# First cross-attention batch: four of six terms' parts written first, keys loaded and maxima taken chunk by chunk

### What does this kernel compute?

```python
x = x + tanh(g_xattn[0]) * _L0_xattn_ref(_layernorm(x), ctx_1024, ctx_1024, ...)
x = x + tanh(g_ffn[0]) * _L0_ffn_ref(_layernorm(x), ...)
...
q = _proj_heads(query, Wq, bq) * (1.0 / math.sqrt(D))
k = _proj_heads(key, Wk, bk)
v = _proj_heads(value, Wv, bv)
scores = jnp.einsum('bhqd,bhkd->bhqk', q, k)
attn = jax.nn.softmax(scores, axis=-1)
out = jnp.einsum('bhqk,bhkd->bhqd', attn, v)
return out.transpose(0, 2, 1, 3).reshape(B, T, C) @ Wo.T + bo
```

### What does the change do?

All of it holds for the first batch of the cross stage. `write_first` writes the parts of the first four terms for queries and each chunk of keys, and those of the last two terms later; `fill_first` loads half 0 of group 0's stack chunk by chunk, each with a semaphore of its own, and half 1 when all parts are in DRAM. TensorE's maxima of group 0 run chunk by chunk, the first chunk after five of the eight value jobs, the others after the transposes of batch 1. VectorE splits the queries and chunks 0 and 2, GpSimd chunks 1 and 3 (with `prob[3]` as its scratch), after it has set the fixed rows of groups 1 and 2. Chunks 1 to 3 are split into the unused `prob` buffers, so no split waits for a buffer to be written out; the first exponentials wait for those writes instead. Groups 1 to 3 are loaded as before. Waits on semaphores that count splits are renumbered.

```diff
@@ -158,6 +158,8 @@
         self.v_jobs = ([(0, 2), (2, 4), (4, 6), (6, 8), (8, 10), (10, 11), (11, 12), (12, 13)] if cross
                        else [(0, 2), (2, 4)])
         self.splits = 4 + 4 * self.nc
+
+        self.by_dve, self.by_pool = ([-1, 0, 2], [1, 3]) if cross else ([-1, 0], [])
         q, v = [("Q", 0), ("Q", 1)], [("V", i) for i in range(len(self.v_jobs))]
         gates = [] if cross else [("h",), ("lg",), ("gb",), ("coef",)]
         w = [] if cross else [("W", i) for i in range(4)]
@@ -170,7 +172,7 @@
         self.turn = {op: batch for op, batch, _ in here}
         self.plans = {
             "opening": opening,
-            "prologue": w + q + self.k_tiles + v + [("stats",)] + opening + self.maxima(0)
+            "prologue": w + q + self.k_tiles + self.first_maxima(v, opening)
                         + [("MS", 0), ("M", 0)] + self.maxima(1)[:self.early],
             "first": [op for op in mid if self.turn[op] >= 0],
             "mid": mid,
@@ -181,6 +183,32 @@
         self.tiles = Uses(self.plans, ("S", "M", "xT", "aT", "Q", "K", "h", "gb"))
         self.jobs = Uses(self.plans, ("max", "OT", "O", "V", "lg", "W"))
         self.place({op: banks for op, _, banks in here})
+
+    def first_maxima(self, v, opening):
+
+        if not self.cross:
+            return v + [("stats",)] + opening + self.maxima(0)
+        chunks = [[op for op in self.maxima(0) if op[4] == c] for c in range(self.nc)]
+        return v[:5] + [("stats",)] + chunks[0] + v[5:] + opening + sum(chunks[1:], [])
+
+    def first_split(self, c):
+
+
+        if c in self.by_dve:
+            return "dve", 4 * self.by_dve.index(c)
+        return "pool", 4 * self.by_pool.index(c)
+
+    def splits_before(self, b):
+
+        if isinstance(b, int) and b == 0:
+            return 0
+        return b * self.splits - 4 * len(self.by_pool)
+
+    def fills(self, b, g):
+
+
+        apart = FILL_DMAS // 2 if self.cross and g == 0 else 0
+        return b * (FILL_DMAS * 16) + (FILL_DMAS - apart) * 16
     def maxima(self, g):
@@ -365,6 +393,8 @@
         ctx_loaded = sem("ctx_loaded")
         xres_loaded = sem("xres_loaded")
         fill_done = [sem(f"fill_done{g}") for g in range(G)]
+        first_q = sem("first_q")
+        first_k = [sem(f"first_k{c}") for c in range(NC)]
         parts_out = [sem(f"parts_out{i}") for i in range(2)]
         stored = sem("stored")
         ring_full = sem("ring_full")
...
@@ -416,20 +447,34 @@
             per_batch = len([x for x in range(-1, NC) if (x + 1) % 2 == buffer])
             return buffer, here * len(TERMS) * 16, per_batch * len(TERMS) * 16
+        def first_parts(c):
+
+            if c < 1:
+                return parts[c + 1][:]
+            return prob[c - 1][:].rearrange("p a e n -> p (a e n)").bitcast(BF16)[:, 0:3 * CC * 512]\
+                .rearrange("p (s c n) -> p s c n", s=3, c=CC)
+
         def split_parts(eng, past, b, c, number):
             src, made = (qf[:], ("Q", 1)) if c < 0 else (kf[c % 2][:, :, 0:CW[c]], LAST_K[c])
             buffer, here, per_batch = parts_written(c)
-            out = parts[buffer][:, :, :, 0:src.shape[2]]
-            n = b * st.splits + 4 * (c + 1)
-
-            if c >= 1 or not (isinstance(b, int) and b == 0):
+            first = isinstance(b, int) and b == 0
+            out = (first_parts(c) if first else parts[buffer])[:, :, :, 0:src.shape[2]]
+            r, split, n = rest[:, :, 0:src.shape[2]], splits, st.splits_before(b) + 4 * (c + 1)
+            if first:
+                who, n = st.first_split(c)
+                if who == "pool":
+                    split = split_first
+                    r = prob[3][:, 0, :, 0:src.shape[2]]
+            else:
                 eng.wait_ge(parts_out[buffer], b * per_batch + here - len(TERMS) * 16)
                 eng.sem_inc(past, 1)
+                if isinstance(b, int) and b == 1 and c < 0:
+                    eng.wait_ge(splits, st.splits_before(1))
+                    eng.sem_inc(past, 1)
             eng.wait_ge(tile_done, number(made) + 1)
             eng.sem_inc(past, 1)
-            r = rest[:, :, 0:src.shape[2]]
             eng.tensor_copy(out[:, 0], src).then_inc(split, 1)
             eng.wait_ge(split, n + 1)
             eng.sem_inc(past, 1)
...
@@ -515,12 +560,65 @@
                 return tiles.base(b) + (tiles.loc["mid"][("S", g, NK - 1, 1)] + 1 - tiles.per_iter)
+            def write_first(c, slots):
+
+                width = T if c < 0 else CW[c]
+                cols = slice(0, T) if c < 0 else slice(512 * c, 512 * c + CW[c])
+                which, dst = (0, qd) if c < 0 else (1, kd)
+                who, n = st.first_split(c)
+                for part, step in ((0, 1), (1, 3), (2, 4)):
+                    here = [s for s in slots if TERMS[s][which] == part]
+                    if here:
+                        sp.wait_ge(splits if who == "dve" else split_first, n + step)
+                    for s in here:
+                        sp.dma_start(dst[:, s, :, :, cols], first_parts(c)[:, part, :, 0:width])\
+                            .then_inc(parts_out[(c + 1) % 2], 16)
+
+            def landed(pieces):
+
+                buffer = (pieces[-1] + 1) % 2
+                sp.wait_ge(parts_out[buffer], FIRST * 16 * len([c for c in pieces if (c + 1) % 2 == buffer]))
+
+            def fill_first(stack, src, done, cols, half):
+
+                slots, rows = (slice(0, FIRST), 64) if half == 0 else (slice(FIRST, len(TERMS)), 32)
+                for e in range(2):
+                    sp.dma_start(stack[64 * e:64 * e + rows, 0, :, half, cols],
+                                 src[e, slots, :, :, cols].rearrange("s d h n -> (s d) h n")).then_inc(done, 16)
+
+            chunk = lambda c: slice(512 * c, 512 * c + CW[c])
             sp.wait_ge(tile_done, tiles.at("opening", ("xT", 1)) + 1)
             sp.dma_start(xt[:], x_rows[1]).then_inc(x_loaded, 16)
-            for c in range(-1, NC):
-                write_parts(0, c)
-            parts_in_dram(0)
-            for g in range(3):
+            if cross:
+                early, late = range(FIRST), range(FIRST, len(TERMS))
+                write_first(-1, early)
+                write_first(0, early)
+                landed([-1])
+                fill_first(qst, qd, first_q, slice(0, T), 0)
+                write_first(1, early)
+                landed([0])
+                fill_first(kst, kd, first_k[0], chunk(0), 0)
+                write_first(2, early)
+                landed([-1, 1])
+                fill_first(kst, kd, first_k[1], chunk(1), 0)
+                write_first(3, early)
+                landed([0, 2])
+                fill_first(kst, kd, first_k[2], chunk(2), 0)
+                write_first(0, late)
+                write_first(2, late)
+                landed([-1, 1, 3])
+                fill_first(kst, kd, first_k[3], chunk(3), 0)
+                for c in (-1, 1, 3):
+                    write_first(c, late)
+                parts_in_dram(0)
+                sp.wait_ge(rows_set, 2)
+                fill_first(qst, qd, fill_done[0], slice(0, T), 1)
+                fill_first(kst, kd, fill_done[0], slice(0, KEYS), 1)
+            else:
+                for c in range(-1, NC):
+                    write_first(c, range(len(TERMS)))
+                parts_in_dram(0)
+            for g in range(1 if cross else 0, 3):
                 sp.wait_ge(rows_set, 2 * (g + 1))
                 fill(0, g)
@@ -584,7 +682,11 @@
                 if kind == "max":
                     _, g, hp, qt, c = op
-                    pe.wait_ge(fill_done[g], b * (FILL_DMAS * 16) + FILL_DMAS * 16)
+                    if cross and isinstance(b, int) and b == 0 and g == 0:
+                        pe.wait_ge(first_q, 32)
+                        pe.wait_ge(first_k[c], 32)
+                    else:
+                        pe.wait_ge(fill_done[g], st.fills(b, g))
                     several = [qt] if qt is not None else list(range(QT))
                     for i, qt in enumerate(several):
                         for e in range(2):
@@ -645,6 +747,8 @@
                     _, g, kt, hp = op
                     if kt == 0 and hp == 0:
                         pe.wait_ge(tile_done, (tiles.at(where, ("M", g)) if g else tiles.before(where, ("M", 0))) + 1)
+                        if cross and g == 0 and isinstance(b, int) and b == 0:
+                            pe.wait_ge(fill_done[0], st.fills(0, 0))
                     for half in range(2):
                         for e in range(2):
                             r = slice(64 * e, 64 * e + HALF_ROWS[half])
@@ -762,6 +866,10 @@
                     if hp == 0 and not (isinstance(b, int) and b == 0 and s < NPROB):
                         act.wait_ge(pv_done, b * STEPS + s - NPROB + 1)
+                    if cross and hp == 0 and isinstance(b, int) and b == 0 and s < NPROB:
+                        for c in (NC - 2, NC - 1):
```

(32 more changed lines are left out.)

### What does the profiler show before the change?

How to read it: one execution, slowest core, us unless ns; L and a number is a source line. 1 busy time by engine, 2 the same in 40 slices (tenths; PEclk the granted TensorE clock), 3 DMA queues, 4 the chain that set the end, 5 groups by cost and what they waited for, 6 DMA issues and landing times. The chain is left out here.

```text
span 3951.9 us, 93408 instructions
## 1 busy us (share of the span) xinstructions
PE 3744.8 (95%) x27456; PEld 1414.2 (36%) x27456; DVE 3221.2 (82%) x6141; ACT 2799.4 (71%) x5155; POOL 1036.6 (26%) x1419
## 2 busy tenths in 40 slices
PE   4899999999999999999999999998589999999998
PEld 2233333333333333333333333332234444444443
DVE  5888888888888888888888887886278888888885
ACT  1577777777777777777777776777257777777776
POOL 3213122131221312213121231300234444444441
PEclk7899999999999999999999999999789999999999
DMA  6243343344333343343433434320233333333331
GB/s 182 61 107 101 103 97 86 93 107 109 89 97 90 101 116 90 94 100 98 107 100 95 101 86 108 91 54 12 77 109 116 124 115 124 115 123 116 123 111 56
DMA packets 279026, 393.49 MB, mean 100 GB/s; under 512 B 49794, under 2 KB 200834, under 8 KB 278658
## 3 DMA queue, kind: packets, MB, share of 16 engines
q1 hardware_dynamic: 278658, 388.78, 35.6%
HBM read 217.72 MB, written 170.97 MB: 98 GB/s over the span
## 5 line engine op out<-in xcount | busy, mean ns | idle before, releaser
L895 DVE TENSOR_REDUCE cross_mxp<-cross_bank 128x1 f32<-128x512 f32 (+1 forms) x3328 | 2002.6, 664 | 357.4 <-PE cross_bank L592 343.0
L767 ACT ACTIVATE cross_prob<-cross_bank 128x512 f32<-128x512 f32 (+1 forms) x3328 | 1727.4, 603 | 523.3 <-PE cross_bank L651 504.5
L651 PE MATMUL cross_bank<-cross_qst,cross_kst 64*128 64x512 bf16 (+1 forms) x6656 | 909.9, 379 | 9.5 <-ACT cross_prob L767 6.3
L714 PE MATMUL cross_heads<-cross_prob,cross_vp 128*32 128x512 f32 x6656 | 866.3, 605 | 0.5 <-ACT cross_prob L767 0.3
L895 DVE TENSOR_REDUCE expert_mxp<-expert_bank 128x1 f32<-128x512 f32 x1024 | 635.0, 683 | 87.0 <-PE expert_bank L592 78.7
L592 PE MATMUL cross_bank<-cross_kst,cross_qst 64*128 64x512 bf16 (+1 forms) x4096 | 617.3, 338 | 60.0 <-DVE cross_mxp L895 41.4
L767 ACT ACTIVATE expert_prob<-expert_bank 128x512 f32<-128x512 f32 x1024 | 527.9, 611 | 171.3 <-PE expert_bank L651 168.4
L1065 POOL COPY cross_vp<-cross_vs 128x208 f32<-128x208 f32 x256 | 82.2, 367 | 1633.7 <-DVE cross_vs L913 1035.9
L592 PEld LDWEIGHTS cross_bank<-cross_kst,cross_qst 64*128 64x128 bf16 x4096 | 176.6, 94 | 799.4 <-DVE cross_mxp L895 507.2
L651 PEld LDWEIGHTS cross_bank<-cross_qst,cross_kst 64*128 64x128 bf16 (+1 forms) x6656 | 292.4, 96 | 463.5 <-DVE cross_mxp L895 167.9
L651 PE MATMUL expert_bank<-expert_qst,expert_kst 64*128 64x512 bf16 (+1 forms) x2048 | 283.0, 384 | 12.0 <-DVE expert_mxp L895 5.0
(11 more groups left out here) (166 smaller groups left out, 3160.7 us busy)
## 6 DMA issues: line engine op xcount, KB each, us to landing
cross_k<-cross_parts SPq DMA_DIRECT2D x288, 256.0 KB
cross_kst<-cross_k SPq DMA_DIRECT2D x128, 400.2 KB, 6.5
cross_cT<-in_ctxT SPq DMA_DIRECT2D x16, 1601.0 KB, 8.5
cross_kst<-cross_k SPq DMA_DIRECT2D x128, 200.1 KB, 7.5
cross_q<-cross_parts SPq DMA_DIRECT2D x96, 256.0 KB
expert_q<-expert_parts SPq DMA_DIRECT2D x96, 256.0 KB
expert_k<-expert_parts SPq DMA_DIRECT2D x96, 256.0 KB
cross_qst<-cross_q SPq DMA_DIRECT2D x128, 128.0 KB, 3.7
```

The costliest lines, as they stand in the source:

```text
L651: mm = pe.matmul(psum[banks[e]][0:KR[kt], :], kst[r, g, hp, half, 128 * kt:128 * kt + KR[kt]], qst[r, g, hp, half, :], start=(half == 0), ...
L714: mm = pe.matmul(heads[32 * j:32 * j + 32, :], vp[g % 2][0:KR[kt], kt, VW * j:VW * j + 32], prob[s % NPROB][0:KR[kt], hp, e, :], start=(kt ...
L767: act.activation(prob[s % NPROB][0:KR[kt], hp, e, :], psum[banks[e]][0:KR[kt], :], ACT.Exp)\
L895: dve.tensor_reduce(out, seen, AX.X, ALU.max).then_inc(ring_free, 1)
```

### How long did it take before?

| | |
|---|---|
| median of 3 runs | 3950.27 us |
| lowest, highest | 3946.81, 3962.06 us |
| profiled execution: time, span | 3953.64 us, 3951.9 us |
| busy over the span: PE, DVE, ACT, POOL | 95%, 82%, 71%, 26% |
| DMA: bytes, mean | 393.49 MB, 100 GB/s |

### What was predicted before the run?

The prediction took the first batch's pipeline fill, paced by part writes at about 165 GB/s and then loads, as the bound. Of 31 us won, 5 go to group 1's wait: 3950 - 26 = 3924, taken as 3925 us, range 3916 to 3938.

### What happened to the run time?

About level: a run takes 0.41% less time than it did.

| | before | changed |
|---|---|---|
| median | 3947.55 us (7 runs) | 3932.88 us (7 runs) |
| lowest, highest | 3944.34, 3962.06 | 3924.53, 3940.28 |
| profiled execution: time, span | 3953.64, 3951.9 us | 3933.76, 3932.0 us |

The ratio, worked out over all runs, is 0.9959, with a 95% interval of 0.9943 to 0.9975. That is 16 us; the medians differ by 14.7 us, where 25 were forecast. It is a gain, but within half a per cent.

What follows compares the result with a forecast made beforehand.

Steps and rivals of the forecast that it cites:

- the order of transfers on the DMA queue: First batch, cross stage: group 0's maxima start while later parts are still written, ending near 77 us instead of 108.
- The bound: Group 1's load, landing near 84 to 86 us: its maxima wait, costing 5 of 31 us won; 26 remain.
- the queue's times: DMA queue, first batch: first key chunk lands near 44 us, writes end about 70, group 1 lands near 84 to 86.
- This second term: Splits before the first batch: GpSimd's casts and subtractions, 1.04 and 2.13 us, make its chunk ready near 35 us.
- The step that failed: Later cross-stage work queues behind the first maxima, so the 26 us shift should reach the end almost whole.
- the strongest way to the other side: Chopped loads with 1 KB rows and landing waits starve the first batch: about 3960 us; chance of slower 0.04.

Runs made afterwards that it cites:

- a second comparison: Changed kernel and kernel before each run once more, unaltered: changed 3931.89 us median (4 runs), ratio 0.9956; before 3946.02 us (10 runs).

### Why the prediction held in its range, and where it went wrong

The prediction was 3925 us, 3916 to 3938, with a chance of 0.70 for a gain of over half a per cent. Measured were 3932.88 us (ratio 0.9959, interval 0.9943 to 0.9975). That is inside the range, but the gain in the medians is 14.7 us and not 25, and so within half a per cent, to which it gave 0.26.

**The main cause of the gain is the order of transfers on the DMA queue.** The prediction said that the pace before is set by the stream of parts to DRAM at about 165 GB/s and then by loads, and that letting group 0 be loaded among the writes moves its maxima forward. The traces show it: the first maxima start at 49.4 us instead of 78.3, and the maxima of group 1 at 88.2 instead of 111.4. With all writes put back ahead of the loads, and every other part of the change kept, the kernel took 3951.00 us, 1.0003 of before (0.9993 to 1.0013). It was 2.2 us ahead at the first group of batch 0 and level from the second on. So the early order is needed for all of the gain. Two things in it were not separated: that loads are let in among the writes, and that the ten writes of the last two terms are put off. Nor were the free buffers taken away while the loads stayed early.

**The bound was named rightly, its size was not.** The prediction said that the total of bytes is the same, so group 1's load hardly moves, and a part of the shift turns into a wait for it. TensorE did wait until 87.47 us. The forecast was that the maxima of group 0 end 31 us earlier and 5 go to this wait; they ended 26.0 us earlier (82.4 instead of 108.4 us) and 2.7 went to it, which left 23.3 us and not 26 for the start of group 1's maxima. The two misses partly cancel. With the old order of TensorE's and VectorE's work on group 0 these maxima ended 5.4 us later, but the lead over before in the cross stage was 20.6 us instead of 23.1 to 23.9: about half of the head start falls into that wait. With group 1's first half loaded ahead of the late writes the wait vanished and the lead rose to 26.4 us.

**First step too good: the queue's times.** The prediction put the first piece at 44 us and group 1's landing at 84 to 86; measured were 48.8 and 87.5 us. Its own figures (writes until 70 us, then 2.2 MB at 205 GB/s) give 80.7 us; the 3 to 5 us up to its 84 to 86 it did not name, and that they brought it near the measured time was luck. What lies there is a gap: the last write was issued by 68.9 us, SyncE then waited 4.5 us for the parts to be in DRAM, and the rate fell to 2 GB/s for 3 us from 72 us. The kernel before shows such a gap too (27 GB/s in one slice at 63 to 66 us). And the split of the first key chunk took 8.1 us instead of 4.3, as GpSimd works beside it; the prediction took the times from rows in which the other engine was not splitting. This second term cost little: with all splits on VectorE the first chunk was done 3.1 us earlier, and group 1's maxima started at 86.43 us instead of 88.17. Those 1.7 us were lost again to a lower clock of TensorE before the next group (shortfall 9.1 us instead of 6.5), and the lead was 22.8 us, against 23.1 and 23.9 with sharing.

**The step that failed: that a shift at the start reaches the end almost whole.** It reaches batch 14 whole. The copy of the transposed maxima into `qst`, a mark that recurs for every group, is 23.9 us ahead of before at the second group of batch 0 and still 23.5 us ahead at 2427 us. But the medians differ by 14.7 us, and by 16.1 in a second comparison. What lies between is a later stretch of the same instructions, the last two cross batches and the whole expert stage, which took 1490.8 to 1512.0 us in eight traces of six kernels. What differs there is TensorE's granted clock, which is at 0.50 for parts of this stretch. Summed up as (1 - granted clock) x time, the shortfall is 48 to 69 us; the stretch less this shortfall is 1442 to 1443 us in seven traces and 1440 in the eighth. In the two traces of the changed kernel the shortfall was 62 us, in the two of before 58 and 51. So the missing 7 to 9 us are lost after batch 13, as time at the lower clock. It is not a chance of the traced runs: by the medians the stretch takes 1503 to 1504 us in the changed kernel (11 runs) and 1495 in the kernel before. Nor does it follow from the gain at the start: with all splits on VectorE, and 1.1 us less lead at most, the traced run had the shortest stretch (by the median 1495 us), and the kernel took 3924.72 us (4 runs), a ratio of 0.9942 (0.9925 to 0.9959), which is the gain that the lead promises. Why the changed kernel spends more time at the lower clock there stays open, since no run changed the late clock by itself. The prediction named no term for it, and its chance of 0.70 for more than half a per cent was too high for a lead of 23 us beside a scatter of 20 us.

**Not met:** the strongest way to the other side, that chopped loads starve the first batch (3960 us). From group 1's maxima to 480 us, in batches 0 and 1, the only waits of TensorE, VectorE and ScalarE for a DMA were, in the first trace, 2.7 us of TensorE for group 1's load and 0.8 us of ScalarE for a write. From the first group of batch 0 to the second the lead fell from 26.0 to 23.9 us in one trace and from 26.7 to 23.1 in the other, and not after that. Of this 1.4 us in both are work or waiting, and 0.7 and 2.1 us are a larger clock shortfall than before.

### What carries over to other kernels?

In a start-up that goes through DRAM and back, look for the first piece that anyone downstream can use, and order the queue by need: the same bytes in another order moved the maxima by 23 us, while more buffers, a second engine for the splits and finer work behind the loads gave nothing without that. Then work out what the next consumer waits for, since the shift is cut down to that. And follow a gain of half a per cent by a mark through the whole trace, with a second trace of each kernel, before the difference of medians is read as its size. Where the same instructions take longer, sum up the granted clock over that stretch before you look for another cause.

### What did the runs show of the hardware?

- VectorE and GpSimd slow each other. A cast of 128 x 1024 from float32 to bfloat16 takes VectorE 0.69 us alone, 1.62 to 2.69 beside GpSimd's memsets and 2.28 to 2.40 beside its casts and subtractions. A subtraction with two inputs stays at 1.23 us beside the memsets (23.62 us in the timeline of the changed kernel) but takes 1.82 beside GpSimd's subtraction, which itself takes 2.88 instead of 2.13 us. The Trainium skill (SBUF — State Buffer, Who interferes with whom) says that VectorE's casts can hold the port pair shared with GpSimd, and that an instruction with two SBUF inputs contends with a GpSimd instruction that reads SBUF but not with one that only writes it. This case's rows agree with both for tiles of 1024 elements: 1.23 us beside the memset and 1.82 us beside the reading instruction. Beside GpSimd's short subtraction of 128 x 130 (at 39.33 us in the changed kernel), which reads SBUF too, VectorE's subtraction stays at 1.23 us.
- The time of one and the same stretch of instructions scatters with the time at the lower clock (granted clock 0.50, which is 1.2 of 2.4 GHz), one for one: 1490.8 to 1512.0 us with shortfalls of 48 to 69 us, and 1440 to 1443 us without them.
- After the last loop iteration TensorE idles without a wait that the profile shows, once, ending 14 to 16 us past the mark of batch 14 (the copy of its first group's transposed maxima): 4.9 us in one trace of the changed kernel and 2.4 in the other, 3.5 and 4.9 us in the two traces of before. The same code can so differ by 2.5 us at this place alone.
